# Edge-weight lookups in two PSUM banks of their own, in the third pass of a four-layer graph network

### What is the reference?

```python
def _L2_gnn_ref(x, edge_index, edge_type, W_l, W_r, b, emb, gamma, beta):
    ...
    seg = dst * t + edge_type
    msgs = x[src]
    sums = jax.ops.segment_sum(msgs, seg, num_segments=n * t).reshape(n, t, d)
    cnt = jax.ops.segment_sum(jnp.ones((seg.shape[0],), x.dtype), seg, num_segments=n * t).reshape(n, t, 1)
    mean = sums / jnp.maximum(cnt, 1.0)
    h = jnp.einsum('ntd,tdo->no', mean, W_l) + x @ W_r.sum(0) + (b.sum(0) + emb.sum(0))
    mu = jnp.mean(h, axis=-1, keepdims=True)
    var = jnp.var(h, axis=-1, keepdims=True)
    y = (h - mu) * jax.lax.rsqrt(var + LN_EPS) * gamma + beta
    return jax.nn.relu(y)
```

### What does the change do?

The three pieces of the lookup of both chunks of a pair (2 x 18 columns) go to the first 36 columns of PSUM bank 2 or 3, which nothing else uses in this pass, and no longer to columns 128 to 145 of each half of bank 6 or 7, which hold the sums. What TensorE waits for ahead of a lookup changes with it: from the adds of the pair two before (`added`) to the weighing of the pair two before (`c6`).

```diff
         tr_ps, pre_ps, sum_ps = banks[0:2], banks[2:6], banks[6:8]
         count_ps = banks[5]
+        look_ps = [b[:, 0:2 * 3 * TYPES].rearrange("p (k q t) -> p k q t", k=2, q=3) for b in banks[2:4]]
         total_ps = psum[:, 0:NB * D]
...
                     dve.wait_ge(p.looked, START + i * PAIRS + (n + 1))
                     dve.wait_ge(p.c6, START + i * BODY + 2 * n)
                     dve.tensor_tensor(c6.rearrange("p k (q t) -> p k q t", q=3),
-                                      sum_ps[n % 2].rearrange("p (k f) -> p k f", k=2)[:, :, D:D + 3 * TYPES]
-                                      .rearrange("p k (q t) -> p k q t", q=3),
+                                      look_ps[n % 2],
                                       types1h[:, bass.ds(i * BODY + 2 * n, 2), :].unsqueeze(2)
                                       .to_broadcast([P, 2, 3, TYPES]), ALU.mult).then_inc(p.c6, 1)
...
                 def look_up(i, n, blks):
                     pe.wait_ge(p.turned_out, START + i * PAIRS + (n + 1))
-                    pe.wait_ge(p.added, START + i * BODY + 2 * (n - 1))
+                    pe.wait_ge(p.c6, START + i * BODY + 2 * (n - 1))
                     for k in range(2):
-                        last = pe.matmul(sum_ps[n % 2][:, k * 256 + D:k * 256 + D + 3 * TYPES],
+                        last = pe.matmul(look_ps[n % 2][:, k, :, :].rearrange("p q t -> p (q t)"),
                                          ot_bf[:, n % 4, k * P:(k + 1) * P],
                                          icnt_pieces[:, bass.ds(blks[2 * n + k], 1), :, :]
                                          .rearrange("p a q t -> p (a q t)"), start=True, stop=True)
```

### What does the profiler show before the change?

How to read it: one execution, slowest core, us unless ns; L and a number is a source line. 1 busy time by engine, 2 the same in 40 slices (tenths; PEclk the granted TensorE clock), 3 DMA queues, 4 the chain that set the end, 5 groups by cost and what they waited for, 6 DMA issues and landing times.

```text
span 4788.8 us, 89945 instructions
## 1 busy us (share of the span) xinstructions
PE 3441.6 (72%) x19852; PEld 2701.6 (56%) x19853; DVE 2635.9 (55%) x8701; ACT 1385.9 (29%) x3324; POOL 2741.0 (57%) x2814
## 2 busy tenths in 40 slices
PE   6986664888883876777776867777688766663877
PEld 3665554777762875555555645555475444442775
DVE  6333325666620366777774477777443455666364
ACT  2321110000010403333335633333484333333411
POOL 0157777777766710777765557776570566663720
PEclk6588885555555998888888988888898555555997
DMA  9234433222232983777786567777772111114983
GB/s 294 73 99 131 132 127 87 52 53 53 52 16 75 400 259 102 181 185 183 189 166 167 140 169 184 185 180 187 140 198 95 37 45 45 45 45 57 403 269 91
DMA packets 666452, 669.48 MB, mean 140 GB/s; under 512 B 117649, under 2 KB 542970, under 8 KB 666249
## 3 DMA queue, kind: packets, MB, share of 16 engines
q0 software_dynamic: 134688, 357.94, 27.9%
q1 hardware_dynamic: 531690, 310.62, 24.2%
HBM read 434.62 MB, written 233.72 MB: 140 GB/s over the span
## 4 chain that ended last, share of the span: by engine, by line
PE 27%; issue 18%; POOL 17%; DVE 16%; DMA 13%; DVEq 5%; ACT 3%; POOLq 0%; SPq 0%; ACTq 0%
POOL records L755 7%; POOL arena L761 5%; DMA arena<-src_local_by_group 5%; PE psum L1881 4%; PE psum L2022 4%; DVE arena L1314 4%; DMA arena<-table_uw,gather_index_ring 3%; PE psum L1878 3%; POOL arena L827 2%; DMA arena<-backward_messages,run_of_lane 2%; DVEq L1317 2%; PE psum L1916 2%; DVE arena L1330 1%; POOL arena L810 1%; DVE arena L1415 1%
## 5 line engine op out<-in xcount | busy, mean ns | idle before, releaser
L761 POOL DMA_INDIRECT arena<-table_uw,gather_index_ring x864 | 870.0, 1007 | 630.6 <-DVE gather_index_ring L1309 330.6
L1314 DVE TENSOR_TENSOR arena<-arena,psum 128x128 f32 (+1 forms) x1980 | 565.7, 286 | 442.5 <-PE psum L1881 161.6
L761 POOL DMA_INDIRECT arena<-table_y,gather_index_ring x432 | 409.2, 947 | 351.5 <-issue 122.5
L761 POOL DMA_INDIRECT arena<-x_in_rows,gather_index_ring x432 | 426.1, 986 | 139.2 <-issue 115.3
L755 POOL DMA_INDIRECT records<-arena,sort_index_ring x392 | 381.9, 974 | 199.2 <-issue 118.5
L1945 PE MATMUL psum<-arena 128*128 128x128 f32 x1728 | 337.8, 323 | 185.0 <-ACT arena L1011 172.2
L1935 PE MATMUL psum<-arena 128*128 x2592 | 461.7, 320 | 0.0
L1945 PEld LDWEIGHTS psum<-arena 128*128 128x128 f32 x1728 | 251.1, 209 | 279.1 <-DVE arena L1314 237.3
L1003 ACT ACTIVATE arena<-psum 128x256 bf16<-128x256 f32 x434 | 166.3, 383 | 813.6 <-PE psum L1927 805.7
L1927 PE MATMUL psum<-ident,arena 128*128 128x128 f32 x868 | 220.7, 343 | 218.3 <-issue 111.3
L1935 PEld LDWEIGHTS psum<-arena 128*128 128x128 bf16 x2592 | 289.8, 112 | 108.2 <-issue 0.2
(11 more groups left out here) (300 smaller groups left out, 6659.4 us busy)
## 6 DMA issues: line engine op xcount, KB each, us to landing
arena<-src_local_by_group SPq DMA_DIRECT2D x252, 256.0 KB, 8.5
backward_messages<-arena SPq DMA_DIRECT2D x108, 516.0 KB
arena<-source_rows SPq DMA_DIRECT2D x108, 512.0 KB, 4.7
arena<-records SPq DMA_DIRECT2D x108, 512.0 KB, 4.4
source_rows<-arena SPq DMA_DIRECT2D x1, 27648.0 KB
arena<-table_uw,gather_index_ring POOLq DMA_INDIRECT x864
arena<-ea_in_rows SPq DMA_DIRECT2D x98, 128.0 KB, 2.3
table_y<-arena SPq DMA_DIRECT2D x25, 384.0 KB, 2.3
```

Source lines behind the costliest of these rows:

```text
L761: pool.indirect_dma_start(out=gat_sb[:, n, k, 0:wide], out_offset=None, in_=rows, in_offset=bass.IndirectOffsetOnAxis(ap=gring[:, 2 * n + ...
L1314: dve.tensor_tensor(slot, slot, ps, ALU.add).then_inc(p_added, 1)
```

### How long did it take before?

| | before |
|---|---|
| median of three runs | 4781.59 us (4778.28 to 4781.68) |
| profiled execution, its time | 4790.97 us |
| profiled execution, its span | 4788.8 us |
| mean granted TensorE clock | 0.736 of full speed |
| busy: PE, DVE, ACT, POOL | 72%, 55%, 29%, 57% of the span |
| third pass, first to last lookup | 3740.5 to 4361.7 us |

### What was predicted before the run?

The third pass was taken as bound by the chain of waits through VectorE, with GpSimd's floor close behind. Six pairs a body gain 2.6 us, 70 us over 27 bodies, giving 4711 us, between 4693 and 4733 us.

### What happened to the run time?

Faster: a run takes 1.2% less time than it did.

The changed kernel takes 4716.33 us (median of 4 runs, 4713.94 to 4735.71) against 4780.49 us before (4 runs, 4778.28 to 4781.68), a ratio of 0.9875 with a 95% interval of 0.9849 to 0.9902: 64 us less. The profiled execution has a span of 4714.0 us against 4788.8 us. The granted TensorE clock is at 0.50 of full speed throughout the third pass in both, which is the 1.2 GHz level, so no part of what the pass gained comes from the clock.

The account below looks back on a forecast made before the run.

Parts of the forecast that it names:

- the chain of waits through VectorE: Third pass: the lookup waits for VectorE's adds of the pair two before, so 0.71 us of VectorE's time is lost.
- 0.40 us a pair: Third pass: the freed lookup runs beside the adds, so the weighing starts earlier, 0.40 us less of each 2.7 us.
- 27 bodies, 70 us: Third-pass loop: six pairs of eight gain, 2.6 us of a body's 23.2 us; the 27 bodies give 70 us.
- The floor of GpSimd: Third pass: a gather costs GpSimd 1.23 us, 16 take 19.7 us; at 20.6 us a body just not reached.
- The way to no gain: Third pass: adds wait for sums' matmuls instead; pair keeps 2.7 us, about 4783 us; chance 0.04 within 0.2%, 0.02 slower.

### Why was the prediction right, and what its size missed?

The forecast was 4711 us, in a range of 4693 to 4733 us; 4716.33 us was measured. **Main cause:** a wait that the kernel had for the shared PSUM bank. TensorE held each lookup (the matmul that fetches the weights of a pair of chunks of 128 edges) until VectorE had added the sums of the pair two before, and VectorE, which weighs the looked-up columns next, idled until the lookup came. With the wait moved, VectorE's idle time ahead of the weighings fell from 154.5 to 87.2 us, and the pass took 558.8 us in place of 625.2 us. With the new banks but the old wait put back the kernel took 4772.52 us against 4770.60 us before on the same chip, ratio 1.0001 (0.9989 to 1.0013): the banks alone bring nothing, the gain comes with the wait. No run dropped the wait and kept the shared banks.

- **What bounds the pass.** The prediction said that the chain of waits through VectorE sets the pace, with 0.71 us idle ahead of each weighing. It held: that idle time fell to 0.28 us, and a pair took 2.25 us in place of 2.67 us. With the old wait kept for every other lookup, just the freed pairs became quicker (2.67 to 2.25 us and the like), the held ones stayed at 2.67 and 2.78 us, and the pass lost 29.8 us.
- **0.40 us a pair.** The lookup was to start 0.31 us after the transposes, a distance read off the seam between two loop bodies, where it wasn't held; it starts 0.28 us after them. Six of the eight pairs of a body were to gain, and did: five of them 0.38 to 0.44 us, the first one 0.68 us where 0.6 us had been said. A body went from 23.21 to 20.57 us, 2.64 us less against 2.6 us.
- **27 bodies, 70 us.** This is the term that was mis-sized: the pass gained 66.4 us. The sum took all bodies as alike. The last 30 us or so are not: the lanes of empty chunks all gather one row, such gathers came 1.64 us apart with the DMA engines 0.9 busy, and there the gathers and not the lookups set the pace. The kernel before, slower in itself, kept the pace of its weighings to the end and lost 0.7 us of its pass to them, the changed one 6.4 us. With the blank lanes spread over 128 rows in both kernels the passes took 624.5 and 552.4 us, a difference of 72.1 us: by itself the change is worth a little more than the 70 us, 2.66 us a body.
- **The floor of GpSimd.** Its gathers, 16 a body, were named as a floor close behind and just not reached; that holds, but it lies at 20.0 us a body, not at the 19.7 us of the sum. Busy time plus the idle time put down to issue, divided by the gathers, leaves out the gap of those gathers whose idle time another engine ended; starts read off the timeline are 1.25 us apart. With a quicker VectorE (its f32 one-hot left out) the body stopped at 20.02 us, the median. GpSimd's waits for others fell from 87.3 to 19.4 us, so little more was to be had.
- **The way to no gain.** It was that the adds would then wait for the sums' matmuls. They wait 21.0 us in 397 of them after and 19.5 us in 400 before: nothing moved there. TensorE's work a pair, 0.28 us to the lookup, 0.25 us from it to the sums, and 1.20 us of sums, fits in 2.25 us.
- **The rest of the time.** The medians differ by 64.2 us, the passes of the profiles by 66.4 us; the stages around the pass moved by some microseconds either way without a change in them.

The Trainium skill's page "Perfetto Trace Analysis", section "Optimizing Tensor Performance", advises that independent matmul groups rotate through different PSUM banks, so that one group's evacuation overlaps the next one's matmuls. The trace agrees: the lookup of 4004.52 to 4004.84 us now runs beside the adds of 4004.10 to 4004.81 us, where before it began 0.14 us behind them.

### What carries over to other kernels?

Where a matmul's result shares a PSUM bank with an older one, look at what it waits for: here the lookup waited for VectorE to finish with the sums, though their columns are apart. If a bank is free, the second result's place there lets that wait go; the move alone gains nothing. To size such a gain, find a spot in the same trace where the instruction isn't held (the loop's seam here), take its distance from there, check that the next engine in line has the slack (here GpSimd, 20.0 us of a 23.2 us body), and look whether the first and last bodies of the loop are like the others. Read the effect from the changed stage too, not only from the whole time, where other stages move by several microseconds by themselves.

### What did the runs show of the hardware that wasn't expected?

A gather of 128 rows whose indices are all the same is slower than one of rows that differ, with the same bytes. In the changed kernel the gathers of random rows kept the DMA engines 0.19 busy at 46 GB/s; those of row 0 alone 0.87 to 0.94 busy at 39 to 41 GB/s, one in 1.64 us by the starts of the sums that need them, where GpSimd issued them 1.25 us apart. With the blank lanes on rows 0 to 127 the share was 0.17 to 0.18 at 50 to 53 GB/s. It cost 0.7 us of the pass in the kernel before, and 6.4 us once the pass came near to the gathers' pace.
